# Two-layer AdaLN, attention and mixture-of-experts kernel: norms applied by ScalarE with a bias from VectorE

### Which function is being tuned?

```python
h = _layernorm(x) * (1 + ca) + sa      # norm 0 of a layer
x = x + ga * attention(h)              # layer 0: retention with group norm; layer 1: chunked softmax attention
h = _layernorm(x) * (1 + cb) + sb      # norm 1 of a layer
x = x + gb * experts(h)                # top 2 of 8 experts, width 512

def _layernorm(x, axis=-1, eps=1e-05):
    m = jnp.mean(x, axis=axis, keepdims=True)
    v = jnp.var(x, axis=axis, keepdims=True)
    return (x - m) / jnp.sqrt(v + eps)
```

### What does the change do?

The last part of a norm moves from VectorE to ScalarE: VectorE computes `-mean * rstd` for the two tiles of a batch (128x2), and ScalarE then computes `xh = rstd * X + shift` in two operations. This now holds for batches 1 to 7 of norm `0_0`, 0 to 6 of `0_1`, 4 to 7 of `1_0` (as before) and 0 to 6 of `1_1`; the other batches stay on VectorE. In layer 0 ScalarE does norm 1 behind its copy `k_tok` and norm 0 behind `gn_avg`; VectorE's shift of norm 0 stands directly behind that of norm 1, ahead of `group_stats`, where the two operations of norm 0 stood behind `group_scale`. For `1_1` VectorE's shift is in slot 9 and ScalarE's part at the end of slot 11, while GpSimd's `modulate_rows`, which waits for it, stays in slot 10. The shift gets a place of its own (in `gap_den`), and the semaphores follow.

```diff
--- before.py
+++ after.py
@@ -135,7 +135,7 @@
     **{f"gathered{r}": 16 * uses_of(r) for r in range(RING)},
     **dict.fromkeys(("ranks_ps", "counts_ps", "total_b", "picked_b", "tiles_before_b", "src_row", "tile_exp",
                      "gap_exp", "weights"), 1),
-    "gap": 4, "shift": NB,
+    "gap": 4, "shift": NB - 1,
     "pv_": 4 * NB, "slot_ps": CHOICES * NT, "hot_lane": CHOICES * NT, "hot_vals": 2, "gb_bc": 16,
     **{f"mod_bc{r}": 16 * NB // 4 for r in range(4)},
     "h_stored": 16 * NB // 2, "pair_in": 64 * NB // 2,
@@ -268,6 +268,7 @@
         gap = sb("gap", [NT])
         gap_exp = sb("gap_exp", [NT])
         gap_den = sb("gap_den", [NT])
+        shift = gap_den[:, 0:2 * KT].rearrange("p (w k) -> p w k", w=2)
         weight = sb("weight", [CHOICES, NT])
         picked_b = sb("picked_b", [E, NT], BF16)
         tiles_before_b = sb("tiles_before_b", [E, NT], BF16)
@@ -1043,12 +1044,13 @@
                     ve.tensor_scalar(xh[:, which, b % 2, k], X[:, b * KT + k, :], mv[:, which, k, 0:1], rstd[:, which, k:k + 1],
                                      ALU.subtract, ALU.mult).then_inc(sem[f"xh{tag}"], 1)
 
-            def norm_shift(b):
-
-                ve.wait_ge(sem["rstd1_0"], base["rstd1_0"] + b + 1)
-                ve.wait_ge(sem["xh1_0"], base["xh1_0"] + 2 * b)
-                ve.scalar_tensor_tensor(out=gn_ve[:, 0:KT], in0=mv[:, 0, :, 0], scalar=-1.0, in1=rstd[:, 0, :],
-                                        op0=ALU.mult, op1=ALU.mult).then_inc(sem["shift1"], 1)
+            def norm_shift(l, which, b):
+
+                tag = f"{l}_{which}"
+                ve.wait_ge(sem[f"rstd{tag}"], base[f"rstd{tag}"] + b + 1)
+                at_least(ve, sem[f"xh{tag}"], 2 * b, base[f"xh{tag}"])
+                ve.scalar_tensor_tensor(out=shift[:, which], in0=mv[:, which, :, 0], scalar=-1.0, in1=rstd[:, which, :],
+                                        op0=ALU.mult, op1=ALU.mult).then_inc(sem[f"shift{tag}"], 1)
 
             def read_logits(l, b):
                 ve.wait_ge(sem[f"logits_ps{l}"], base[f"logits_ps{l}"] + b + 1)
@@ -1088,17 +1090,15 @@
 
             def group_var(b):
                 ve.wait_ge(sem["gn_avg"], b + 1)
-                ve.scalar_tensor_tensor(out=gn_ve[:, 0:1], in0=gn_avg[:, 0:1], scalar=gn_avg[:, 0:1], in1=gn_avg[:, 1:2],
-                                        op0=ALU.mult, op1=ALU.subtract).then_inc(sem["shift0"], 1)
-                ve.wait_ge(sem["shift0"], b + 1)
+                done(ve.scalar_tensor_tensor(out=gn_ve[:, 0:1], in0=gn_avg[:, 0:1], scalar=gn_avg[:, 0:1], in1=gn_avg[:, 1:2],
+                                             op0=ALU.mult, op1=ALU.subtract))
                 ve.tensor_scalar(gn_ve[:, 1:2], gn_ve[:, 0:1], -1.0, EPS, ALU.mult, ALU.add).then_inc(sem["gn_var"], 1)
 
             def group_scale(b):
                 ve.wait_ge(sem["gn_rstd"], b + 1)
                 if b == 0:
                     ve.wait_ge(sem["late_in"], 16 * 5)
-                ve.tensor_tensor(gn_ab[:, 0:1], gn_rstd[:, :], gn[:, 0:1], ALU.mult).then_inc(sem["gn_a"], 1)
-                ve.wait_ge(sem["gn_a"], b + 1)
+                done(ve.tensor_tensor(gn_ab[:, 0:1], gn_rstd[:, :], gn[:, 0:1], ALU.mult))
                 ve.scalar_tensor_tensor(out=gn_ab[:, 1:2], in0=gn_avg[:, 0:1], scalar=gn_ab[:, 0:1], in1=gn[:, 1:2],
                                         op0=ALU.mult, op1=ALU.subtract).then_inc(sem["gn_b"], 1)
 
@@ -1223,10 +1223,15 @@
                 if y is not None:
                     read_logits(0, y)
                 if h is not None:
-                    norm_apply(0, 1, h)
+                    if h == NB - 1:
+                        norm_apply(0, 1, h)
+                    else:
+                        norm_shift(0, 1, h)
                     if h == NB - 1:
                         modulate_half(0, h)
                         some(picks[0], None)
+                if n is not None and n > 0:
+                    norm_shift(0, 0, n)
                 if z is not None:
                     group_stats(z)
                     if z == NB - 1:
@@ -1245,8 +1250,6 @@
                     mask_state(m)
                 if z is not None:
                     group_scale(z)
-                if n is not None and n > 0:
-                    norm_apply(0, 0, n)
                 if z is not None:
                     group_apply(z)
                 if z == NB - 1:
@@ -1486,7 +1489,7 @@
                     if (s, g) in ((0, 5), (1, 9), (2, 10)):
                         norm_apply(1, 0, n)
                     if g == 4 and s >= 3 and n is not None:
-                        norm_shift(n)
+                        norm_shift(1, 0, n)
                     if g == 9 and 2 <= s and s + 2 < NB:
                         mix(0, s + 2)
                     if g == 7 and z is not None:
@@ -1496,7 +1499,10 @@
                         if z == NB - 1:
                             some(picks[1], 3)
                     if g == 9 and z is not None:
-                        norm_apply(1, 1, z)
+                        if z == NB - 1:
+                            norm_apply(1, 1, z)
+                        else:
+                            norm_shift(1, 1, z)
                         if z == NB - 1:
                             modulate_half(1, z)
                             some(picks[1], None)
@@ -1538,12 +1544,17 @@
                     i = act.activation(q_heads[b % 2][:, j, :], qk[:, b % 3, 0:T], ACT.Copy, scale=const("quad")[:, j:j + 1])
                 i.then_inc(sem["q_heads"], 1)
 
-            def norm_by_scale(b):
-                act.wait_ge(sem["shift1"], base["shift1"] + b - 3)
-                at_least(act, sem["x_t_ps1"], cnt(b - 2), base["x_t_ps1"])
+            def norm_by_scale(l, which, b, first):
+
+                tag = f"{l}_{which}"
+                act.wait_ge(sem[f"shift{tag}"], base[f"shift{tag}"] + b - first + 1)
+                if which == 0:
+                    at_least(act, sem[f"x_t_ps{l}"], cnt(b - 2), base[f"x_t_ps{l}"])
+                else:
+                    at_least(act, sem[f"h_mul{l}"], cnt(b - 2), base[f"h_mul{l}"])
                 for k in range(KT):
-                    act.activation(xh[:, 0, b % 2, k], X[:, b * KT + k, :], ACT.Identity, bias=gn_ve[:, k:k + 1],
-                                   scale=rstd[:, 0, k:k + 1]).then_inc(sem["xh1_0"], 1)
+                    act.activation(xh[:, which, b % 2, k], X[:, b * KT + k, :], ACT.Identity, bias=shift[:, which, k:k + 1],
+                                   scale=rstd[:, which, k:k + 1]).then_inc(sem[f"xh{tag}"], 1)
 
             def first_part(l, b):
 
@@ -1591,6 +1602,8 @@
                     act.wait_ge(sem["k_tok_ps"], m + 1)
                     at_least(act, sem["state_ps"], m)
                     act.copy(k_tok[:, :], P1[:, 0:P]).then_inc(sem["k_tok"], 1)
+                if h is not None and h < NB - 1:
+                    norm_by_scale(0, 1, h, 0)
                 if s == 1:
                     act.wait_ge(sem["mod_rows_ps"], 1)
                     act.copy(mod_rows[:, :], Y0[:, P:2 * P]).then_inc(sem["mod_rows"], 1)
@@ -1598,6 +1611,8 @@
                     act.wait_ge(sem["gn_avg_ps"], z + 1)
                     at_least(act, sem["gn_b"], z)
                     act.copy(gn_avg[:, :], P2[:, 0:2]).then_inc(sem["gn_avg"], 1)
+                if n is not None and n > 0:
+                    norm_by_scale(0, 0, n, 1)
                 if a is not None:
                     if a == 0:
                         act.wait_ge(sem["consts_in"], 16)
@@ -1743,11 +1758,13 @@
                     if g == 8 and y is not None:
                         keep_h2(1, y)
                     if g == 6 and s >= 3 and b["next"] is not None:
-                        norm_by_scale(b["next"])
+                        norm_by_scale(1, 0, b["next"], 4)
                     if g == 8 and 2 <= s and s + 2 < NB:
                         mix1(0, s + 2)
                     if g == 9 and a is not None:
                         keep_v()
+                    if g == 11 and z is not None and z < NB - 1:
+                        norm_by_scale(1, 1, z, 0)
 
             gap_exp_of(1)
             expert_tiles(1)
@@ -1758,8 +1775,7 @@
         def _(gp):
             def inverse_root(l, which, b):
                 gp.wait_ge(sem[f"var{l}_{which}"], base[f"var{l}_{which}"] + b + 1)
-                if (l, which) == (1, 0):
-                    at_least(gp, sem["xh1_0"], 2 * b, base["xh1_0"])
+                at_least(gp, sem[f"xh{l}_{which}"], 2 * b, base[f"xh{l}_{which}"])
                 gp.tensor_tensor(rstd[:, which, :], var_eps[:, which, :], half_neg[:, :], ALU.pow)\
                   .then_inc(sem[f"rstd{l}_{which}"], 1)
 
```

### What does the profiler show before the change?

One profiled execution on the slowest core, in us unless ns is written; L12 is line 12 of the kernel. 1 busy time (PEld: TensorE's weight loads), 2 busy tenths in 40 slices (PEclk: granted clock), 3 DMA queues, 4 the chain that ended last, 5 costly groups with the idle time before them and its releaser, 6 DMA issues.

```text
span 542.3 us, 13526 instructions
## 1 busy us (share of the span) xinstructions
PE 478.7 (88%) x4631; PEld 355.7 (66%) x4635; DVE 370.8 (68%) x1035; ACT 267.7 (49%) x701; POOL 282.9 (52%) x357
## 2 busy tenths in 40 slices
PE   7887888757999998478999999999669999999996
PEld 5555555434799998133455555555336999999975
DVE  4899999878477776237988887872684555555424
ACT  1744334111577775021477776566125666666620
POOL 4434454340654440746678865556304766776620
PEclk9899999987999999699999999999978999999999
DMA  8713344020222222124434432419210111111216
GB/s 245 223 50 83 96 112 122 15 73 6 60 70 70 70 71 49 39 84 127 113 110 126 121 123 73 120 51 303 70 33 25 49 49 46 51 50 49 47 56 203
DMA packets 52996, 47.91 MB, mean 88 GB/s; under 512 B 6768, under 2 KB 43888, under 8 KB 52928
## 3 DMA queue, kind: packets, MB, share of 16 engines
q1 hardware_dynamic: 47080, 35.47, 22.5%
q0 software_dynamic: 4768, 9.77, 6.8%
q10 hardware_dynamic: 1080, 1.79, 1.0%
HBM read 34.50 MB, written 11.47 MB: 85 GB/s over the span
## 4 chain that ended last, share of the span: by engine, by line
PE 56%; DVE 17%; POOL 9%; issue 9%; DMA 5%; ACT 3%; SPq 1%; DVEq 0%; POOLq 0%; ACTq 0%
PE bank L819 15%; PE pair L830 13%; PE pair L819 5%; PE bank L909 4%; POOL rot L1882 3%; PE pair L889 3%; PE pair L876 2%; DVE probs L1074 2%; PE pair L790 2%; PE bank L797 2%; PE bank L806 2%; DVE xh L1043 1%; PE pair L868 1%; DVE rest L1074 1%; DVE parts L1074 1%
## 5 line engine op out<-in xcount | busy, mean ns | idle before, releaser
L1849 POOL DMA_INDIRECT probs<-h_d,src_row x78 | 75.4, 966 | 75.5 <-PE bank L806 40.5
L819 PE MATMUL bank<-probs,stack_q 128*128 128x128 f32 x708 | 92.2, 276 | 1.4 <-ACT probs L1618 1.4
L819 PEld LDWEIGHTS bank<-probs,stack_q 128*128 128x128 f32 x708 | 85.3, 192 | 2.6 <-ACT probs L1618 2.6
L830 PE MATMUL pair<-qk,stack_k 128*128 128x128 f32 x624 | 82.6, 275 | 0.1
L830 PEld LDWEIGHTS pair<-qk,stack_k 128*128 128x128 f32 x624 | 75.8, 192 | 0.5 <-issue 0.5
L1717 ACT ACTIVATE probs<-pair 128x512 f32<-128x512 f32 x96 | 55.8, 595 | 20.9 <-PE pair L889 20.0
L1855 POOL DMA_INDIRECT ye_d<-probs,dst_row x39 | 38.5, 988 | 27.7 <-DVE probs L1365 27.4
L1925 POOL TENSOR_SCALAR_AFFINE_SELECT probs<-probs 128x512 f32<-128x512 f32 x64 | 40.6, 643 | 19.5 <-ACT probs L1717 19.2
L1428 DVE TENSOR_REDUCE row_max<-pair 128x2 f32<-128x512 f32 x64 | 43.6, 687 | 8.6 <-PE pair L876 7.5
L1763 POOL TENSOR_TENSOR rstd<-var_eps,half_neg 128x2 f32<-128x2 f32 x32 | 22.6, 709 | 48.9 <-DVE var_eps L1032 48.6
L1882 POOL DMA_INDIRECT rot<-ye_d,slot_i x32 | 31.4, 980 | 20.6 <-DMA ye_d<-probs 13.1
(11 more groups left out here) (244 smaller groups left out, 1033.2 us busy)
## 6 DMA issues: line engine op xcount, KB each, us to landing
W<-in_w SPq DMA_DIRECT2D x16, 256.0 KB, 3.3
mod_bc<-mod_d SPq DMA_DIRECT2D x16, 192.0 KB, 5.1
parts_d<-parts SPq DMA_DIRECT2D x8, 384.0 KB, 3.2
ye_d<-probs SPq DMA_DIRECT2D x39, 64.0 KB, 1.6
W_up<-in_up_w SPq DMA_DIRECT2D x8, 256.0 KB, 3.9
h_d<-h_tok SPq DMA_DIRECT2D x16, 128.0 KB, 2.5
W<-in_gate_w SPq DMA_DIRECT2D x8, 256.0 KB, 4.8
W<-in_down_w SPq DMA_DIRECT2D x8, 256.0 KB, 4.8
```

The costliest lines, as they stand in the source:

```text
L819: i = pe.matmul(at[r % 2][:, k * P:(k + 1) * P], w_now[:, r % 2, which, k * P:(k + 1) * P], x_t[:, r % 2, :], start=True, stop=True)
L830: i = pe.matmul(Y_ROWS[r % 2], hid_t[:, r % 2, k * P:(k + 1) * P], w2_now[:, r % 2, k, :], start=(k == 0), stop=(k == FK - 1))
L1849: gp.indirect_dma_start(out=x_rows[:, n % RING, :], out_offset=None, in_=h_d[l], in_offset=bass.IndirectOffsetOnAxis(ap=src_row[:, n:n + 1 ...
```

### What were the times without the change?

| what | value |
|---|---|
| median of 3 runs | 542.82 us (542.19 to 549.81) |
| the profiled execution's own time | 544.02 us |
| its span | 542.3 us, mean granted TensorE clock 0.965 |
| TensorE busy | 478.7 us (88%) |
| VectorE busy | 370.8 us (68%) |
| GpSimd busy | 282.9 us (52%) |
| ScalarE busy | 267.7 us (49%) |

### What happened to the run time?

Change in run time: +0.44%.

| | before | after |
|---|---|---|
| median | 544.70 us (42 runs, 541.84 to 560.27) | 548.52 us (42 runs, 545.0 to 568.29) |
| ratio of after to before | | 1.0044, 95% interval 1.0025 to 1.0064 |
| profiled execution: own time, span | 544.02, 542.3 us | 548.37, 546.5 us |
| mean granted TensorE clock there | 0.965 | 0.956 |

The kernel is slower by 0.44%, about 2.4 us. The ratio leaves out runs that were disturbed (over 1.5% longer than the fastest of their kernel), which the medians contain. The prediction had it 3.3 us faster, and its range ended at 543.2 us.

What follows compares the result with a forecast made beforehand. Prediction: VectorE bounds layer 0 and TensorE, busy 16.00 of 16.00 us, layer 1; 542.8 less 3.7 for layer 0 plus 0.4 for layer 1 gives about 539.5 us, range 535.8 to 543.2 us.

Steps and rivals of the forecast that it cites:

- The term for the wait: Layer 1: GpSimd waits for the later normed tile ahead of its causal selects, delaying TensorE; 0.2 us lost in each of seven steps.
- The way that the prediction named for the other side: GpSimd's wait costs its full 0.7 us in all seven layer 1 steps, layer 0 gives only 3 us: 544.5 us.
- The gain set against it: Layer 1, two steps in which VectorE also mixes layer 0's experts: about 0.5 us gained in each.
- four steps with two norms: Layer 0, steps carrying both norms: 0.8 us gained in each, 3.2 us in all.
- the three last steps: Layer 0, steps carrying only norm 1: VectorE would wait for TensorE and ScalarE; zero gain, minus 0.4 us for the last.
- the prediction's terms up to there (3.2 and 0.9): Layer 0: 3.2 us gained in four steps with both norms, about 0.9 us in three early steps with only norm 0.

### Why was the prediction wrong?

**The main cause of the outcome.** The loss comes from layer 1's second norm. ScalarE makes the normed tile at the end of slot 11, while GpSimd, which works its program in order, asks for it in slot 10. From first to last addition to X, layer 1's attention took 94.84 us before and 99.00 after, with TensorE's clock granted at 1.00 all through in both. With this norm alone put back on VectorE it took 94.82 us; with this norm alone moved, and layer 0 left as it was, 98.82 us, and that kernel was slower than before by 0.59% (0.25 to 0.93%).

**How the wait travels.** GpSimd stood waiting for the tile for 10.8 us in five waits between 284 and 372 us (1.0 us in six before). Its causal selects stand behind that in its program and came 1.89 us late against the addition to X of their step. TensorE's product needs a select: it waited 4.0 us in seven waits (0.2 us in one before), and began 0.74 us late in the step looked at. Moving only GpSimd's request one slot later, behind the select, brought the waits of TensorE down to 0.9 us and the stretch to 95.59 us, with ScalarE still doing the norm. So it is not ScalarE's work: with the norm on VectorE and ScalarE given two useless operations in the same place, the stretch took 94.84 us.

**The step that failed.** The prediction saw this mechanism: it had the selects 1.8 us late (measured 1.89), a slack of about 1.2 us before TensorE's product needs them (measured 1.15, the 1.89 less the product's 0.74), and a loss of up to 0.6 us in a step. Then it counted only 0.2 us for each of seven steps, and set 1.0 us of gain against it. The term for the wait was the one that failed, by its size: the measured loss is 4.2 us over the seven steps, 0.6 us in the mean, with 0.42 to 0.90 us in six of them and nothing in the last. In the step looked at, the product was 0.74 us late and the step 0.74 us longer, the full difference of delay and slack. The way that the prediction named for the other side, with 0.7 us in all seven steps, came close. It gave no reason for counting a third of the loss that it had worked out: in the rows that it read, TensorE was busy 16.00 of 16.00 us (339 to 355 us), which leaves no idle time to take up a late product.

**The gain set against it did not come.** Two steps in which VectorE also mixes layer 0's experts were to give 0.5 us each. These steps show a loss as well: from the first to the second addition to X it took 15.97 us before and 16.39 after, and from the second to the third 16.30 and 17.04.

**Layer 0 went the right way, and its size was off.** The prediction took 0.8 us off each of four steps with two norms, 3.2 us in all; measured were 0.42, 0.17, 0.49 and 0.50 us, 1.6 in all. One of them shows where it went (11.79 to 11.30 us). A norm takes 0.5 us of VectorE's time from its own start to that of the next operation, and not 0.6, as successive operations overlap (63.80 to 64.31 us, where the norm itself is shown with 0.59 us). For norm 0, 0.39 us of it stayed as a gain (2.83 to 2.44 us from the group's variance to its application). For norm 1 only 0.09 us did by the start of the group statistics: those came 0.41 us behind the start of its shift, as VectorE had to wait for the other norm's `rstd` (0.19 us) and the statistics read a tile `y_t` that ScalarE had only just delivered. The prediction had this limit for the three last steps, where it counted nothing, and left it out for the four full ones. With the second norm of both layers put back on VectorE a full step took 11.45 and 11.58 us, so norm 1 is worth 0.15 to 0.3 us there, more than is seen by the start of the statistics. By the sixth of the eight additions to X, layer 0 was 2.24 us ahead, where the prediction's terms up to there (3.2 and 0.9) give 4.1. The next step lost 0.74 us of that. The prediction counted zero for it, but 0.44 us come from its own late tile: GpSimd's `h_tok`, which waits for that tile, now runs beside a 128x1 operation of VectorE, and this took 0.65 us and not 0.21. At the last addition 1.33 us were left, where the prediction had 3.7. The Trainium skill ("Perfetto Trace Analysis", Optimizing Scalar/DVE Operations) says that moving operations to ScalarE may make sense where VectorE is saturated; the trace agrees for layer 0, where VectorE was busy 10.72 of 11.00 us and a step gained up to 0.50 us. In layer 1 VectorE was busy 12.77 of 16.00 us, so the condition was not met there.

**What the clock took back.** The prediction had no term for TensorE's clock. In the profiled execution of after it fell to its lower level (0.50 of 2.4 GHz, 1.2 GHz) from about 267.5 to 273 us, which the profile of before does not show. Windows of after: window, then its length, PE, PEld, DVE, ACT, POOL, granted clock, DMA share, GB/s.

```profile
264.00:266.00 2.00, 1.59 (x19) 0.70 (x17) 2.00 (x5) 1.19 (x2) 1.38 (x3) 1.00 0.42 141
266.00:268.00 2.00, 1.70 (x19) 0.82 (x21) 1.97 (x7) 0.00 (x1) 1.62 (x2) 0.76 0.33 84
268.00:270.00 2.00, 2.00 (x17) 1.10 (x16) 1.82 (x7) 1.54 (x3) 1.89 (x3) 0.50 0.45 131
270.00:272.00 2.00, 2.00 (x13) 1.05 (x11) 0.46 (x1) 0.49 (x2) 1.41 (x2) 0.50 0.39 111
272.00:274.00 2.00, 2.00 (x18) 0.65 (x17) 1.29 (x2) 1.21 (x3) 1.17 (x2) 0.53 0.28 73
```

The step with this stretch took 15.99 us from one normed input of attention (`h_t`) to the next, and 13.79 us before: 2.2 us. None of the norms that the change moves is at work in it. The kernel with layer 1's norm put back shows a fall at about 268 to 275 us too, and this step took 15.90 us in it. With GpSimd's request moved, a kernel whose program is the same up to there, the profile shows no fall, and the step took 13.80 us. So these 2 us go with the clock. That is also why layer 0's gain, plain in the trace, is not seen in the time: the runs of the kernel with layer 1's norm put back were granted 0.950 in the median, with 0.959 for before beside them, and a straight line of time over granted clock puts that kernel 1.9 us (0.8 to 2.9) below before at equal clock. What brings the lower clock about stays open. All four variants that keep some of the change in layer 0 were granted less (0.950 to 0.956 in the median) than before beside them (0.959), and the one with layer 0 as before was not (0.9575, with 0.958 beside it), so the change in layer 0 may have a part in it. But it is not the earlier start alone that brings the fall at 268 us: the kernel with layer 0 as before shows it as well (0.61 and 0.54 granted between 268 and 272 us, 15.75 us for the step), and the one with GpSimd's request moved, as fast in layer 0 as the change, does not.

**The sum.** At the first `h_t` of layer 1 the profiled execution of after is 2.4 us ahead (227.75 and not 230.16 us). The step with the fall of the clock costs 2.2 us, and 1.1 us more go in the other steps up to the first addition to X (293.13 and not 292.25 us). Their cause is not known; the kernel with GpSimd's request moved, with the same program up to there, does not lose them (290.14 us, still 2.1 us ahead). The stretch with the moved norm costs 4.2 us, and 0.8 us are gained behind it: -2.4 + 2.2 + 1.1 + 4.2 - 0.8 = 4.3, against 4.2 us between the two spans. The timed runs differ by about 2.4 us and not 4.3: a profile shows one execution, and runs of one kernel differ by more than that. Against the forecast of 3.3 us gained, the largest miss is layer 1's stretch (4.2 us lost where 0.4 were counted); then come what went with the clock and beside it ahead of that stretch (3.3 us, no term) and layer 0 (1.3 us gained and not 3.7).

### What carries over to other kernels?

When a producer moves to another engine's later slot, walk on through the program of the engine that consumes it: everything behind the wait is late too, and the first of those with a reader on the bounding engine sets the price. If that engine is busy all of the time, count the delay less the slack in full for a step, unless something in the trace speaks for less; here six steps of seven paid it or near it. Look also at what the late work will now run beside: in layer 0 it met a VectorE operation and cost 0.44 us. And subtract from a freed engine's time what it will next wait for: of 0.5 us freed ahead of layer 0's group statistics, 0.09 us had come out by their start.

### What did the runs show of the hardware?

A 128x1 operation of VectorE took 1.12 us while GpSimd added two 128x512 tiles (1.27 us), and 0.22 us in a step without that addition. Timeline of after, in both:

```profile
66.66 1.27 POOL L1849 TENSOR_TENSOR qk<-rot 128x512 f32<-128x512 f32 x1
66.82 1.12 DVE L1102 SCALAR_TENSOR_TENSOR gn_ab<-gn_avg,gn_ab,gn 128x1 f32<-128x1 f32 x1
...
100.47 0.22 DVE L1102 SCALAR_TENSOR_TENSOR gn_ab<-gn_avg,gn_ab,gn 128x1 f32<-128x1 f32 x1
```

The first ends within 0.01 us of the addition (67.94 and 67.93 us). The operation of 0.65 us beside `h_tok` does the same (99.42 and 99.40 us). The Trainium skill ("GPSIMD Engine Reference", Specifications) has GpSimd's interfaces to SBUF shared with VectorE, with contention for VectorE's operations that have two inputs in SBUF; these rows agree. So about 0.9 us of VectorE's "busy" time in each full step of layer 0 looks like a wait for GpSimd: the operation takes 1.11 or 1.12 us in all four of them, before and after.

In after, TensorE's clock fell at about 267.5 us behind stretches in which TensorE was busy 1.59 and 1.70 of 2.0 us, and in before it was busy as much without a fall (1.56, 1.64 and 1.65 of 2.0 us between 264 and 270 us). Runs of one kernel on one chip differ by several microseconds, with the granted clock and also at the same one: 19 runs of before, granted 0.959 to 0.972, took 540.98 to 547.53 us, and the seven of them granted 0.959 took 544.33 to 547.53.
